# Two launch blocks made one, and the weight maxima taken in two rounds

**Profiler page.** The page is one execution under the profiler, slowest core; times in us unless marked ns, Lnnn a source line. Parts: engine busy times, 40 slices in busy tenths (PEclk is TensorE's granted clock), DMA queues, the critical chain, the costliest instruction groups (busy, mean ns, idle before and its releaser), DMA issues. The chain is left out here.

```text
span 238.5 us, 5377 instructions; the slowest of 8 cores (224.7 to 238.5 us)
## 1 busy us (share of the span) xinstructions
PE 180.0 (75%) x2079; PEld 127.9 (54%) x2079; DVE 162.7 (68%) x379; ACT 131.1 (55%) x238; POOL 110.3 (46%) x144
## 2 busy tenths in 40 slices
PE   0120126639879999999999999996986988968781
PEld 0110023213336767777677676785774877836561
DVE  5240698774997998888987677778983423585455
ACT  2002074425378897878778787774385434155560
POOL 5570300081036667666657566584499610033450
PEclk9999999997999999999999999999799599999999
DMA  3899299024663324433344224431000000000002
GB/s 72 231 166 86 37 250 336 5 44 89 134 132 66 81 60 99 103 69 71 66 102 96 61 59 91 99 69 35 3 3 0 3 0 3 0 0 3 0 3 89
DMA packets 13773, 17.37 MB, mean 73 GB/s; under 512 B 3362, under 2 KB 9778, under 8 KB 13620
## 3 DMA queue, kind: packets, MB, share of 16 engines
q1 hardware_dynamic: 12772, 15.83, 27.8%
q0 software_dynamic: 384, 1.05, 4.8%
q10 hardware_dynamic: 592, 0.15, 0.3%
HBM read 6.51 MB, written 0.52 MB: 30 GB/s over the span
## 5 line engine op out<-in xcount | busy, mean ns | idle before, releaser
L756 POOL TENSOR_TENSOR prob_lo<-prob 128x448 f16<-128x448 f32 (+1 forms) x80 | 76.1, 954 | 56.3 <-ACT prob L832 53.7
L832 ACT ACTIVATE prob<-ps,coef 128x448 f32<-128x448 f32 (+1 forms) x80 | 58.5, 734 | 29.8 <-PE ps L1074 29.3
L1118 PE MATMUL ps<-v_hi,prob 128*128 128x65 f16 x320 | 40.0, 197 | 2.1 <-POOL prob_lo L756 2.1
L1119 PE MATMUL ps<-v_lo,prob 128*128 128x64 f16 x320 | 40.0, 196 | 0.0
L1074 PE MATMUL ps<-q,k 65*128 65x512 f16 (+7 forms) x128 | 36.4, 296 | 0.0
L1071 PE MATMUL ps<-q,k 128*128 128x512 f16 (+7 forms) x128 | 35.5, 295 | 0.8 <-DMA k<-k_pair 0.8
L1118 PEld LDWEIGHTS ps<-v_hi,prob 128*128 128x128 bf16 x320 | 31.3, 100 | 5.9 <-POOL prob_lo L756 1.5
L1119 PEld LDWEIGHTS ps<-v_lo,prob 128*128 128x128 bf16 x320 | 29.8, 100 | 8.1 <-issue 0.4
L1121 PE MATMUL ps<-v_hi,prob_lo 128*128 128x65 f16 x256 | 33.9, 196 | 0.0
L1087 PE MATMUL ps<-k,q 128*128 128x512 f16 (+1 forms) x96 | 30.7, 347 | 0.6 <-DVE row_max L1026 0.4
L1023 DVE CUSTOM_DVE_ANT_0 masked_scores<-ps,causal_f 128x512 bf16<-128x512 f32 x32 | 22.0, 688 | 9.3 <-PE ps L1087 9.2
(11 more groups left out here) (219 smaller groups left out, 406.5 us busy)
## 6 DMA issues: line engine op xcount, KB each, us to landing
k<-k_pair SPq DMA_DIRECT2D x48, 128.0 KB, 2.4
q<-q_pair SPq DMA_DIRECT2D x48, 64.0 KB, 2.1
wkvu_f<-L_attn_w_kv_up SPq DMA_DIRECT2D x1, 1024.0 KB, 13.6
wq_f<-L_attn_w_q SPq DMA_DIRECT2D x1, 1024.0 KB, 22.7
wpr_f<-L_ffn_w_proj SPq DMA_DIRECT2D x1, 1024.0 KB, 8.5
wo_f<-L_attn_w_out SPq DMA_DIRECT2D x1, 1024.0 KB, 10.8
wfc_f<-L_ffn_w_fc SPq DMA_DIRECT2D x1, 1024.0 KB, 13.0
resid<-emb SPq DMA_DIRECT2D x2, 256.0 KB, 9.6
```

The source lines that it names most:

```text
L756: pool.tensor_tensor(prob_lo[:, h % 2, span], prob[:, h % 2, span], prob[:, h % 2, :].bitcast(BF16)[:, 2 * span.start + 1:2 * span.stop:2] ...
L832: act.activation(prob[:, h % 2, g_at[g]:g_at[g] + g_width[g]], ps[:, S_BANK + n % 2, 0:g_width[g]], ACT.Exp, bias=coef[:, 3:4], scale=coef ...
L1118: pe.matmul(dst, p_hi, v_hi[:, par, kt, a, :], start=(kt == 0), stop=False)
L1119: pe.matmul(dst[:, 0:HD], p_hi, v_lo[:, par, kt, a, :], start=False, stop=False)
```

**Timings so far.**

| what | value |
|---|---|
| time, median of 3 runs | 238.1 us (235.73 to 241.49) |
| the profiled execution | 240.31 us; span of its slowest core 238.5 us |
| spans of cores 0 to 7 | 227.4, 233.4, 235.0, 224.7, 236.6, 227.8, 224.7, 238.5 us |
| core 7, share of the span busy | PE 75%, DVE 68%, ACT 55%, POOL 46% |
| core 7, TensorE busy from 80 to 120 us | 40.00 of 40 us |
| core 7, DVE busy from 60 to 80 us, from 80 to 120 us | 18.24 of 20 us; 34.42 of 40 us |
| core 7, loads to landing, median | w_kv_up 13.6 us, w_q 22.7 us, one gathered tile 9.5 us |
| core 7, GpSimd's fill of a row of the keys' tile | 49.14 to 52.64 us |

**Computes.**

```python
h = take(weights, positions(tokens))                 # (4, 1024, 256)
x = layernorm(h)
latent = x @ w_kv_down                               # rank 128
k, v = split(latent @ w_kv_up)                       # w_kv_up (128, 2048)
q = x @ w_q                                          # w_q (256, 1024)
att = softmax(where(causal, q @ k.T / 8, -inf))      # 16 heads of 64
h = h + (att @ v) @ w_out
x2 = layernorm(h)
r = relu(x2 @ ternary(w_fc).T + gate * (x2 @ v_.T @ fast_b.T @ u.T))
out = h + (r * r) @ ternary(w_proj).T
```

**Modification.** The first two blocks become one, so that no engine waits for all others between them. The maxima come in two rounds: w_kv_down, the keys' columns and the values' columns of w_kv_up first (each with a scale of its own), w_q's later, behind the second four tiles' statistics. The first four tiles' x goes through to the latent before the second four are begun, and slots -5 and -4 form the first keys and values from it. The tokens lie as 8 rows of 128 instead of one row of 1024. u, v and fast_b are loaded behind the gathers, w_proj in slot -1, w_fc in slot 1 and w_out in slot 3; the row sums of w_proj move from the first block to slots 0 and 1, those of w_fc from slots 1 and 2 to 4 and 5, and the signs follow. A row of constants in the keys' tile is set by a transfer instead of by GpSimd. Several buffers share memory with others (the gathered rows with yT, w_kv_up's load with w_fc's).

```diff
-    KVD, KVU, WQ, WO = range(4)
+    KVD, WK, WV, WQ, WO = range(5)
...
-                    statistics(0)
-                    dve.wait_ge(top_shared, 1)
-                    then(dve.tensor_copy(pow2[:, 0:3], ps[:, TOP_BANK, 0:3]))
-                    then(dve.reciprocal(winv[:, 0:3], pow2[:, 0:3]))
-                    dve.tensor_scalar(winv[:, 0:3], winv[:, 0:3], W_TOP, None, ALU.mult).then_inc(winv_ready, 1)
-                    dve.wait_ge(winv_ready, 1)
-                    norm_scales(0)
-                    weight_low(dve, 0)
-                    weight_low(dve, 1)
-                    statistics(1)
-                    x_low(0)
-                    norm_scales(1)
-                    coefficients()
-                    weight_low(dve, 2)
-                    lat_low(0)
-                    x_low(1)
-                    dve.wait_ge(lat_lo, 1)
-                    dve.tensor_tensor(lat_v0[:, :, :], latT[:, :, 0:P],
-                                      alive_row[:, :].unsqueeze(1).broadcast_to([P, 2, P]), ALU.mult)
-
...
-                    act.wait_ge(winv_ready, 1)
-                    weight_high(act, 0)
-                    weight_high(act, 1)
-                    normalise(0)
-                    weight_high(act, 2)
-                    x_high(0)
-                    root(1)
-                    normalise(1)
-                    lat_high(0)
-                    x_high(1)
-                    weight_high(act, 3)
-                    lat_high(1)
...
-            SLOTS = range(-4, NH + 2)
+            SLOTS = range(-5, NH + 2)
...
             def jobs_of(s):
                 if s < -1:
-
-                    pairs_jobs = [[(kind, p, half) for kind, half in (("k", 0), ("k", 1), ("q", 0))] for p in range(2)]
-                    return (pairs_jobs + [[("v", 0, 0), ("v", 0, 1)]])[s - SLOTS[0]]
+                    return {-5: [("k", 0, 0), ("k", 1, 0), ("v", 0, 0)],
+                            -4: [("v", 0, 1)],
+                            -3: [("k", 0, 1), ("q", 0, 0), ("k", 1, 1)],
+                            -2: [("q", 1, 0), ("v", 0, 2)]}[s]
+                if s == -1:
+                    return [("v", 0, 3), ("fbv", 0, 0)]
                 if s % 2 == 0:
...
-            PR_SIGNS_AT = range(0, 4)
-            FC_ROWS_AT = (1, 2)
-            FC_SCALED_AT = 2
-            FC_SIGNS_AT = range(4, 4 + KH)
+            PR_ROWS_AT = (0, 1)
+            PR_SIGNS_AT = range(2, 6)
+            FC_ROWS_AT = (4, 5)
+            SCALED_AT = (1, 5)
+            FC_SIGNS_AT = range(6, 6 + KH)
             U_SUM_AT = 3
...
+                    sp.dma_start(tok_i[:, :], tokens.rearrange("o (t p) -> (o t) p", p=P)).then_inc(tokens_in, 16)
+                    sp.dma_start(wkvd_f[:, :, :], w_kvd.rearrange("(k p) n -> p k n", p=P)).then_inc(w_in[KVD], 16)
+                    sp.dma_start(wkvu_f[:, 0:NH * HD], w_kvu[:, 0:NH * HD]).then_inc(w_in[WK], 16)
+                    sp.dma_start(wkvu_f[:, NH * HD:], w_kvu[:, NH * HD:]).then_inc(w_in[WV], 16)
+                    sp.dma_start(wq_f[:, :, :], w_q.rearrange("(k p) n -> p k n", p=P)).then_inc(w_in[WQ], 16)
+
+                    for i in range(KT):
+                        sp.wait_ge(rows_in[i], 16)
+                    for half in range(2):
+                        sp.dma_start(resid[BLK * half:BLK * (half + 1), :, :],
+                                     emb[BLK:P, half:KT:2, :]).then_inc(resid_in, 16)
+                    sp.wait_ge(ones_set, 2)
+                    sp.dma_start(k2[HD:HD + 1, :, :].rearrange("o r t -> o (r t)").rearrange("o (a b) -> o a b", a=16),
+                                 row_of_ones[:, :]).then_inc(one_row_set, 16)
+                    sp.dma_start(fbT[:, :], fast_b.rearrange("a b -> b a"), allow_slow_non_contiguous=True).then_inc(small_in, 16)
+                    sp.dma_start(v_f[:, :], v).then_inc(small_in, 16)
+                    sp.dma_start(gate_b[:, :], gate.rearrange("(a b) -> a b", b=1).broadcast_to([P, 1])).then_inc(small_in, 16)
+                    sp.dma_start(u_f[:, :, :], u.rearrange("(k p) r -> p k r", p=P)).then_inc(u_in, 16)
...
+                        if s == -1:
+                            sp.dma_start(wpr_f[:, :, :], w_proj.rearrange("(k p) n -> p k n", p=P)).then_inc(wpr_in, 16)
+                        if s == 1:
+                            sp.wait_ge(w_lo, 3)
+                            sp.dma_start(wfc_f[:, :, :], w_fc.rearrange("(k p) n -> p k n", p=P)).then_inc(wfc_in, 16)
+                        if s == 3:
+                            sp.dma_start(wo_f[:, :, :], w_out.rearrange("(k p) n -> p k n", p=P)).then_inc(wo_in, 16)
...
+
+                    for n in range(3):
+                        weight_high(act, n)
+                    root(0)
+                    normalise_x(0)
+                    x_high(0)
+                    lat_high(0)
+
                     def job_high(job):
...
-                        if s == SLOTS[0]:
-                            weight_high(act, len(MATRICES) - 1)
+                        if s == -4:
+                            root(1)
+                            normalise_x(1)
+                            x_high(1)
+                            lat_high(1)
+                            weight_high(act, 3)
+                        if s == -2:
+                            weight_high(act, 4)
                         if s + 1 in WO_SPLIT_AT:
...
+                    def weight_top(m, w):
+                        dve.wait_ge(w_in[m], 16)
+                        return dve.tensor_reduce(top[:, m:m + 1], w, AX_X if m in (WK, WV) else AX_XY, ALU.max,
+                                                 apply_absolute_value=True)
+
+                    def diagonals(m, count):
+                        dve.tensor_tensor(top_diag[:, 0:count, :], ident[:, :].unsqueeze(1).broadcast_to([P, count, P]),
+                                          top[:, m:m + count].unsqueeze(2).broadcast_to([P, count, P]),
+                                          ALU.mult).then_inc(diag_ready, 1)
+
+                    def weight_scales(m, count, bank):
+                        p2, inv = pow2[:, m:m + count], winv[:, m:m + count]
+                        next_(dve.tensor_reduce(p2, ps[:, bank, 0:count * P].rearrange("p (c n) -> p c n", c=count), AX_X,
+                                                ALU.max))
+                        next_(dve.tensor_single_scalar(p2.bitcast(I32), p2.bitcast(I32), EXP_BITS, ALU.bitwise_and))
+                        next_(dve.tensor_scalar(p2, p2, 2.0 ** -30, None, ALU.max))
+                        next_(dve.reciprocal(inv, p2))
+                        dve.tensor_scalar(inv, inv, W_TOP, None, ALU.mult).then_inc(winv_ready, 1)
+
+                    dve.wait_ge(early_set, 5)
...
+                    dve.tensor_scalar(pos_idx[:, :], back[:, :], -1.0, 1.0, ALU.mult, ALU.add).then_inc(idx_ready, 1)
...
+                    weight_top(KVD, wkvd_f[:, :, :])
+                    weight_top(WK, wkvu_f[:, 0:NH * HD])
+                    next_(weight_top(WV, wkvu_f[:, NH * HD:]))
+                    diagonals(KVD, 3)
+                    dve.wait_ge(top_shared, 1)
+                    weight_scales(KVD, 3, FIRST_BANK)
+                    for n in range(3):
+                        weight_low(dve, n)
+                    statistics(0)
+                    norm_scales(0)
+                    x_low(0)
+                    lat_low(0)
...
+                        if s in PR_ROWS_AT:
+                            k = PR_ROWS_AT.index(s)
+                            dve.wait_ge(wpr_in, 16)
+                            dve.tensor_reduce(row_scale[:, k:k + 1], wpr_f[:, k, :], AX_X, ALU.add,
+                                              apply_absolute_value=True).then_inc(rows_summed, 1)
...
+                    def values_begun():
+                        dve.wait_ge(lat_lo, 1)
+                        dve.tensor_tensor(lat_v0[:, :, :], latT[:, :, 0:P],
+                                          alive_row[:, :].unsqueeze(1).broadcast_to([P, 2, P]),
+                                          ALU.mult).then_inc(lat_v0_set, 1)
+                        dve.wait_ge(ones_set, 1)
+                        for par in range(2):
+                            dve.tensor_copy(v_hi[:, par, 0, :, HD],
+                                            alive_col[:, 0:1].broadcast_to([P, QUAD])).then_inc(alive_set, 1)
...
+                    values_begun()
...
-                        if s == SLOTS[0]:
-                            row_scales(dve, then, PR_ROWS, HID, scaled_rows)
+                        if s == -4:
+                            statistics(1)
+                            norm_scales(1)
+                            next_(weight_top(WQ, wq_f[:, :, :]))
+                            diagonals(WQ, 1)
+                            x_low(1)
+                            dve.wait_ge(top_shared, 2)
+                            weight_scales(WQ, 1, Q_SHARE_BANK)
+                            lat_low(1)
```

(214 more changed lines are left out.)

342 lines of the change are left out of this document (82 added, 260 removed).

**Forecast.** The last core was taken to set the time, by its first score: near 66.5 us, plus an unchanged 171 us mostly with TensorE full, gave 237 us, range 231 to 243 (within 2%: 0.6).

**Outcome.** Run time went up by 4.8%.

The changed kernel takes 249.45 us (median; 248.5 to 256.19), against 239.57 us for the kernel before over the runs taken beside it (median; 235.73 to 245.37): ratio 1.0482, 95% interval 1.0431 to 1.0532. It is slower by 4.8%, outside the forecast's range. Some executions of each kernel ran slow as a whole, the profiled one of the kernel before among them; the ratio leaves them out and is that of the others' means, 249.4 to 237.9 us, not that of the medians. The profiled execution took 247.79 us; its spans are 245.3, 241.6, 244.3, 240.4, 244.6, 244.3, 242.3 and 242.1 us for cores 0 to 7. The cores are close together now, and all above 238.5 us, where the slowest stood before.

What follows compares the result with a forecast made beforehand.

Steps and rivals of the forecast that it cites:

- That the late cores wait for w_q, and that the change ends it: Ahead of the attention: DVE on core 7 stood until 25.45 us for w_q; statistics would begin near 22 us instead of 29.1.
- The lead: At the start of the statistics on the late core: near 22 us instead of 29.1, 7 us gained.
- That most of the lead is given back, because the halves no longer overlap: Statistics to first query's remainder: first half alone 11 us, four jobs 5.5, second half's chain 16.5, ending at 55 us as before.
- First maxima near 58 us: On the late core, ahead of the attention: first maxima start near 58 us instead of 59.07.
- First score near 66.5 us: Start of the attention on the late core: first score near 66.5 us, against 67.53 us on core 7 before.
- 171 us from the first score on, unchanged: From the first score to the end, most of it with TensorE full: 171 us on core 7, expected unchanged.
- The sum: Whole kernel: the late core's first score, near 66.5 us, plus the unchanged 171 us; 237 us expected.
- The strongest way to the other side: Values' columns land at 16 us, GpSimd's fills delay DVE: statistics 26 us, first maxima 63, time 243; slower had chance 0.18.

**Why the prediction was wrong.**

The forecast was 237 us, within 2% of the kernel before; it took 249.45 us, 4.8% more. The main cause of the loss is twofold and was shown by undoing each part: with w_proj's load put back into the idle stretch ahead of the attention the changed kernel took 244.77 us, with the two halves of x overlapped again 241.53 us, and with both 235.12 us, below the kernel before (ratio 0.9899, interval 0.9799 to 0.9998). Most of it lies in the order of the halves (7.9 us undone alone), the rest in one load ahead of a small transfer in the same queue (4.7 us alone). The forecast had allowed for most of the first cost, and not at all for the second.

- **That the late cores wait for w_q, and that the change ends it: right.** Before, the first statistics began between 15.9 and 29.1 us on the eight cores; after, at 18.4 to 19.8 us on all. The forecast put them at 22 us, with the values' columns at 14 us; their maximum began at 9.2 us on core 0, and between 9.2 and 10.5 us on the eight cores. Sharing and scaling, put at 3 us, took 3.8 us on core 0, the splits 4.2 us where 4 was. The lead, from the slowest core before to the slowest after, was 29.1 - 18.4 = 10.7 us, not 7.
- **That most of the lead is given back, because the halves no longer overlap: right in kind, too small in size.** The forecast had 33 us from the statistics to the first query's remainder; it was 37.4 us on core 0 (12.7 to the first latent's remainder where 11 was forecast, 7.4 more to the second statistics with the four jobs between where 5.5 was, 17.3 more to the query where 16.5 was). Over the eight cores it was 34.2 to 37.4 us. With both costs undone it was 26.0 to 28.4 us, and on core 7 before the change 25.9 us. DVE was idle again and again while the other engines handed the one half along (3.5 us ahead of the first latent's remainder alone), and there was no second half to fill it. TensorE stood 5.9 us ahead of the second half's transposes and then worked at the lower of its two clock levels, 1.2 GHz: the granted clock on core 0 was 0.50 from 40 to 57 us, and rose behind work from 52.4 us on with hardly a gap. It had been no faster ahead of that: six matmuls of 128x512 for the first latent took 2.72 us at 27.7 us, where the trace still records a clock of 1.00, and 2.72 us for the second at 46.6 us, where it records 0.50. With both costs undone six of that shape took 1.46 us at 45.7 us on core 7, where the granted clock from 40 to 60 us was 0.89. What the clock alone cost was not tried apart. The Trainium skill ("TensorE: Matmul & The Clock Gate", Part 1) says that the throttled level is the default and that activity releases it; by the times of the matmuls and the rise at 57 us the trace agrees.
- **First maxima near 58 us: met, at 58.5 us, by luck: two errors cancel** (statistics 3.6 us earlier, the way from there 4.4 us longer). The cores that had been early lost, though: from 46.4 to 48.4 us before to 56.5 to 58.6 us after.
- **First score near 66.5 us: the step that failed most.** It came at 72.46 us on the slowest core. The forecast carried over the 8.5 us from the first maxima to the first score (13.9 us as changed), and left out that w_proj's load had been moved into slot -1. There 1 MB stands in the queue ahead of head 0's row of maxima, a transfer of 1 KB for which TensorE waits: 3.9 to 6.0 us on the eight cores, against 0.8 to 1.7 us before. With that load moved early the wait was 1.1 to 1.5 us where one was shown, and the first score on the eight cores came at 65.8 to 68.6 us, around the forecast's place. The wait cost the clock too: on core 0 it fell from 0.99 (57 to 67 us) to 0.52 (67 to 77.5 us), beyond the score itself; from 60 to 80 us it was 0.74, and 0.93 with the load moved early. The Trainium skill ("DMA: Bandwidth & Descriptors", Queues, rings and completion order) says that each transfer engine consumes the descriptors of a ring in order. By that rule the trace agrees: the row needed 5.1 us from issue to use behind the load and 1.9 us without it.
- **171 us from the first score on, unchanged: nearly.** It was 245.3 - 72.46 = 172.8 us, and 172.4 us on the core that scores last in the kernel with both costs undone (232.0 - 59.63). The loads of w_fc and w_out among the heads' transfers do not explain it: all three weights loaded early gave 245.87 us, w_proj alone 244.77 us. The row sums that moved into the first heads' slots, and the lower clock there (0.86 from 60 to 80 us on that core, 1.00 on core 7 before), were not tried apart; this 1 to 2 us stays open.
- **The sum** was one of spans, 66.5 + 171 = 237.5 us, given as a time. The times lie above the longest span: by 1.8 us before, by 2.5 us after. First score 6.0, the rest 1.8, time above span 2.5, and the profiled execution 1.7 us under the median make the 12 us between that sum and the result.
- **The strongest way to the other side** was that values' columns still land at 16 us while GpSimd's fills hold up DVE. The columns came earlier than forecast, so it was not that; that way's 243 us would also have been too low. The hold-up itself is real: in the run with the halves overlapped alone, on the two cores where the columns' maxima began only at 11.3 us, GpSimd's fills held up DVE by over 3 us, and the statistics began at 25.2 and 25.3 us.

What the change earns is the late core's wait for w_q; what it pays is the overlap of two chains and the place of one load. Without the two payments its gain shows, and it is small: 1.0% (interval 0.0 to 2.0%), 235.4 against 237.8 us for the kernel before, the means that the ratio compares. It is a gain of the late cores alone: the spans were 229.0 to 232.2 us, where the kernel before had 224.7 to 238.5 us.

**What to carry to other kernels.**

Where work is moved ahead of a late input, count the whole chain again with the overlap that the new order leaves: a stage that is bound by hand-overs between engines runs at its full latency once its partner stage is gone. Look at every bulk load that a change moves for the small transfers behind it in the same queue, those above all that the busiest engine waits for; bulk belongs where the transfer engines are idle. And a program on several cores ends with the last one: a change that evens out the cores gains only if the common place lies ahead of the old last.

**What the runs showed of the hardware that was not expected.**

A small DVE operation can stand for several of GpSimd's. In the run with the halves overlapped, on core 4 (timelines of DVE, then of POOL):

```profile
17.82 0.18 DVE L728 RECIPROCAL winv<-pow 128x3 f32<-128x3 f32 x1
18.04 3.26 DVE L729 TENSOR_SCALAR winv<-winv 128x3 f32<-128x3 f32 x1
```

```profile
18.04 0.36 POOL L503 CAST causal<-causal_f 128x192 bf16<-128x192 f32 x1
18.32 0.31 POOL L504 CAST ident_h<-ident 128x128 bf16<-128x128 f32 x1
...
20.33 0.94 POOL L520 MEMSET u_parts<- 128x1024 bf16 x1
```

There 384 elements took 3.26 us (0.17 us for the same operation on core 0 as changed), from the start of one of GpSimd's casts to the end of its last fill at 21.27 us. The Trainium skill ("SBUF — State Buffer", SBUF: two separate sides) says that DVE and GpSimd share a port pair which is locked by one of them while the other fully blocks; the trace agrees in that DVE stood while GpSimd worked, but if that lock is the cause, which no run shows, it lasted through eight instructions of GpSimd, not one. The wait makes 3.1 of the some 6 us by which that core began its statistics (25.3 us) behind six others (19.1 to 19.8 us). Core 1 shows the same, until 20.78 us, where GpSimd's last fill ended at 20.75 us:

```profile
17.32 3.46 DVE L727 TENSOR_SCALAR pow<-pow 128x3 f32<-128x3 f32 x1
```

The issue of transfers takes time of its own: on the queue's engine one stands about 0.6 us behind another, so that a head's six transfers fill some 4 us (62.88 to 67.27 us on core 0 as changed), and the row of maxima, written at 64.4 us, was not issued until 67.3 us.

The late cores of the kernel before are one of each two neighbours. In its profiled execution w_q's maximum began at 13.4 and 21.8 us on cores 0 and 1, 24.2 and 13.4 on 2 and 3, 22.9 and 12.2 on 4 and 5, 12.9 and 25.5 on 6 and 7, though each core loads the same bytes. Why is not shown.
